# Output layer-norm statistics of a token-mixing stage: row sums taken with the residual, squares summed on ScalarE

### What is the reference?

```python
def _layernorm(x, axis=-1, eps=1e-05):
    m = jnp.mean(x, axis=axis, keepdims=True)
    v = jnp.var(x, axis=axis, keepdims=True)
    return (x - m) / jnp.sqrt(v + eps)

def reference(x, ctx_2048, L0_xattn_time_decay, ..., L0_ffn_W1, L0_ffn_W2):
    # y_t = (e1 * aa + e2 * v_t) / (e1 * bb + e2), with aa and bb decayed sums
    # of exp(k_t) * v_t and exp(k_t) over the tokens so far
    x = x + _L0_xattn_ref(8, 512, 1024, L0_xattn_time_decay, L0_xattn_time_first, _layernorm(x, axis=-1), ctx_2048)
    # top-2 of 4 experts by a gate, capacity 1024 tokens each, 1024 -> 4096 -> 1024, exact gelu
    x = x + _L0_ffn_ref(_layernorm(x, axis=-1), L0_ffn_Wg, L0_ffn_bg, L0_ffn_W1, L0_ffn_W2)
    return x
```

### Which lines change?

For batches 0 to 6 the 8 `bn_stats` and 4 `bn_aggr` of the output leave VectorE. The residual addition becomes a `scalar_tensor_tensor` that also leaves its row sum; two small operations turn the sums into minus the mean; ScalarE then squares each 128x1024 tile about the mean (`square`, in its loop steps 4 and 5, after `factor`) and accumulates the sum of squares. ScalarE's `seed` moves behind the squares of step 5, GpSimd's `refined(OUT)` from chunk 4 to chunk 5, and the first `normalise` from in front of `factor` in step 6 to behind it. On VectorE the residuals move up by one place and the input statistics of batch b + 2 are spread over three chunks. The last batch keeps the old way.

```diff
@@ -89,6 +89,10 @@
         rstd = sb("rstd", [P, 2, TT])
         shift = sb("shift", [P, 2, TT])
         lg_sb = sb("lg_sb", [P, E])
+        row_sum = sb("row_sum", [P, 2, 2, TT])
+        mean_of = sb("mean_of", [P, 2, 2, TT])
+        square_sum = sb("square_sum", [P, 2, TT])
+        squares = sb("squares", [P, 2, C], BF16)
 
         ps_dn = ps("ps_dn", [P, 2, 2, T])
         ps_y = ps("ps_y", [P, 2, HALF])
@@ -257,9 +264,15 @@
                     pool.wait_ge(refine, made[0])
 
                 seed, var_e, neg_mean, square, fix, half = (ln_tmp[:, side, k, tiles] for k in range(1, 7))
-                pool.wait_ge(mv_ready[side], b + 1 + part)
-                nc.gpsimd.tensor_scalar(var_e, mv[:, side, tiles, 1], LN_EPS, None, ALU.add)
-                step(nc.gpsimd.tensor_scalar(neg_mean, mv[:, side, tiles, 0], -1.0, None, ALU.mult))
+                if side == OUT and b != B - 1:
+                    neg_mean = mean_of[:, b % 2, 1, tiles]
+                    pool.wait_ge(squared, TT * (b + 1))
+                    pool.wait_ge(mean_ready, b + 1)
+                    step(nc.gpsimd.tensor_scalar(var_e, square_sum[:, b % 2, tiles], 1.0 / C, LN_EPS, ALU.mult, ALU.add))
+                else:
+                    pool.wait_ge(mv_ready[side], (1 if side == OUT else b + 1) + part)
+                    nc.gpsimd.tensor_scalar(var_e, mv[:, side, tiles, 1], LN_EPS, None, ALU.add)
+                    step(nc.gpsimd.tensor_scalar(neg_mean, mv[:, side, tiles, 0], -1.0, None, ALU.mult))
                 pool.wait_ge(seed_ready[side], b + 1 + part)
                 step(nc.gpsimd.tensor_tensor(square, seed, seed, ALU.mult))
                 step(nc.gpsimd.tensor_tensor(fix, square, var_e, ALU.mult))
@@ -277,7 +290,7 @@
                     quotient(b, c)
                     if b == 0 and c == 1:
                         refined(IN, 1)
-                    if b and c == 4:
+                    if b and c == 5:
                         refined(OUT, b - 1)
                     if b + 2 < B and c == 6:
                         refined(IN, b + 2)
@@ -297,9 +310,14 @@
 
             def seed(side, b, part=0, tiles=slice(0, TT)):
 
-                act.wait_ge(mv_ready[side], b + 1 + part)
-                nc.scalar.activation(ln_tmp[:, side, 0, tiles], mv[:, side, tiles, 1], ACT.Ln,
-                                     bias=eps[:, 0:1]).then_inc(log_done[side], 1)
+                if side == OUT and b != B - 1:
+                    act.wait_ge(squared, TT * (b + 1))
+                    nc.scalar.activation(ln_tmp[:, side, 0, tiles], square_sum[:, b % 2, tiles], ACT.Ln,
+                                         bias=eps[:, 0:1], scale=1.0 / C).then_inc(log_done[side], 1)
+                else:
+                    act.wait_ge(mv_ready[side], (1 if side == OUT else b + 1) + part)
+                    nc.scalar.activation(ln_tmp[:, side, 0, tiles], mv[:, side, tiles, 1], ACT.Ln,
+                                         bias=eps[:, 0:1]).then_inc(log_done[side], 1)
                 act.wait_ge(log_done[side], b + 1 + part)
                 nc.scalar.activation(ln_tmp[:, side, 1, tiles], ln_tmp[:, side, 0, tiles], ACT.Exp,
                                      scale=-0.5).then_inc(seed_ready[side], 1)
@@ -312,6 +330,14 @@
                     at_least(act, dn_t_ready, CC * (b - 1))
                 nc.scalar.activation(ek[:, b % 2, t], x_sb[:, b % XB, t], ACT.Exp, bias=shift[:, IN, t:t + 1],
                                      scale=rstd[:, IN, t:t + 1]).then_inc(ek_ready, 1)
+
+            def square(b, t):
+
+                act.wait_ge(mean_ready, b + 1)
+                at_least(act, squared, TT * b + t - 1)
+                at_least(act, ln_ready[OUT], b - 1)
+                nc.scalar.activation(squares[:, t % 2], x1_sb[:, t], ACT.Square, bias=mean_of[:, b % 2, 1, t:t + 1],
+                                     accum_out=square_sum[:, b % 2, t:t + 1]).then_inc(squared, 1)
 
             def reciprocal(b, c):
                 n = CC * b + c
@@ -366,8 +392,6 @@
                     after = (b, c + 1) if c + 1 < CC else (b + 1, 0)
                     if before[0] >= 0:
                         reciprocal(*before)
-                    if c == 5 and b:
-                        seed(OUT, b - 1)
                     if c == 7 and b + 2 < B:
                         seed(IN, b + 2)
                     if b == 0 and c == 2:
@@ -379,10 +403,17 @@
                             exp_k(1, c - 2)
                     elif c < TT and b + 1 < B:
                         exp_k(b + 1, c)
-                    if c in (6, 7) and b:
-                        normalise(b - 1, 2 * (c - 6))
+                    if c == 7 and b:
+                        normalise(b - 1, 2)
                     if before[0] >= 0:
                         factor(*before)
+                    if c in (4, 5) and b:
+                        square(b - 1, 2 * (c - 4))
+                        square(b - 1, 2 * (c - 4) + 1)
+                    if c == 5 and b:
+                        seed(OUT, b - 1)
+                    if c == 6 and b:
+                        normalise(b - 1, 0)
                     if c in (6, 7) and b:
                         normalise(b - 1, 2 * (c - 6) + 1)
                     if c == 7 and b and b != B - 1:
@@ -435,15 +466,15 @@
             def stats_of(side, src, t, h):
                 nc.vector.bn_stats(bn[:, side, t, h], src[:, t, h * HALF:(h + 1) * HALF]).then_inc(bn_done[side], 1)
 
-            def input_stats(b, h):
-                for t in range(TT):
+            def input_stats(b, h, tiles=range(TT)):
+                for t in tiles:
                     if h == 0:
                         dve.wait_ge(x_in[b % XB][t], 16 * (b // XB + 1))
                     stats_of(IN, x_sb[:, b % XB], t, h)
 
             def aggregate(side, b, tiles=range(TT)):
 
-                dve.wait_ge(bn_done[side], 2 * TT * b + TT + tiles[-1] + 1)
+                dve.wait_ge(bn_done[side], 2 * TT * (0 if side == OUT else b) + TT + tiles[-1] + 1)
                 for t in tiles:
                     last = nc.vector.bn_aggr(mv[:, side, t], bn[:, side, t].rearrange("p h s -> p (h s)"))
                 last.then_inc(mv_ready[side], 1)
@@ -478,8 +509,24 @@
                 if h == 0:
                     at_least(dve, z_ready, TT * (b - 1) + t + 1)
                 dve.wait_ge(yt_ready, 2 * TT * b + i + 1)
-                nc.vector.tensor_tensor(x1_sb[:, t, cols], x_sb[:, b % XB, t, cols], ps_y[:, i % 2],
-                                        ALU.add).then_inc(x1_ready, 1)
+                if b == B - 1:
+                    nc.vector.tensor_tensor(x1_sb[:, t, cols], x_sb[:, b % XB, t, cols], ps_y[:, i % 2],
+                                            ALU.add).then_inc(x1_ready, 1)
+                    return
+                at_least(dve, mean_ready, b - 1)
+                nc.vector.scalar_tensor_tensor(x1_sb[:, t, cols], x_sb[:, b % XB, t, cols], 1.0, ps_y[:, i % 2],
+                                               ALU.mult, ALU.add,
+                                               accum_out=row_sum[:, b % 2, h, t:t + 1]).then_inc(x1_ready, 1)
+
+            def mean(b):
+
+                at_least(dve, ln_ready[OUT], b - 1)
+                dve.wait_ge(x1_ready, 2 * TT * (b + 1))
+                nc.vector.tensor_tensor(mean_of[:, b % 2, 0], row_sum[:, b % 2, 0], row_sum[:, b % 2, 1],
+                                        ALU.add).then_inc(half_mean, 1)
+                dve.wait_ge(half_mean, b + 1)
+                nc.vector.tensor_scalar(mean_of[:, b % 2, 1], mean_of[:, b % 2, 0], -1.0 / C, None,
+                                        ALU.mult).then_inc(mean_ready, 1)
 
             def output_stats(b, h, tiles=range(TT)):
                 for t in tiles:
@@ -498,29 +545,30 @@
                 else:
                     input_stats(1, 0)
                 chunk(b, 1)
-                if b:
-                    output_stats(b - 1, 0)
-                else:
+                if b == 0:
                     input_stats(1, 1)
                     aggregate(IN, 1)
                 chunk(b, 2)
                 if b:
                     residual(b - 1, 1, 0)
                     residual(b - 1, 1, 1)
+                    residual(b - 1, 1, 2)
                 chunk(b, 3)
                 if b:
-                    residual(b - 1, 1, 2)
                     residual(b - 1, 1, 3)
+                    mean(b - 1)
                 chunk(b, 4)
-                if b:
-                    output_stats(b - 1, 1)
-                    aggregate(OUT, b - 1)
+                if b + 2 < B:
+                    input_stats(b + 2, 0, range(0, 2))
                 chunk(b, 5)
                 if b + 2 < B:
-                    input_stats(b + 2, 0)
+                    input_stats(b + 2, 1, range(0, 2))
+                    input_stats(b + 2, 0, range(2, 3))
                 chunk(b, 6)
                 if b + 2 < B:
-                    input_stats(b + 2, 1)
```

(6 more changed lines are left out.)

### Where does the old version spend its time?

One profiled execution on the slowest core, in us unless ns is written; L12 is line 12 of the kernel. 1 busy time (PEld: TensorE's weight loads), 2 busy tenths in 40 slices (PEclk: granted clock), 3 DMA queues, 4 the chain that ended last, 5 costly groups with the idle time before them and its releaser, 6 DMA issues.

```text
span 2983.3 us, 35190 instructions
## 1 busy us (share of the span) xinstructions
PE 2757.3 (92%) x12708; PEld 2310.0 (77%) x12708; DVE 2266.1 (76%) x2446; ACT 1384.2 (46%) x2009; POOL 1432.9 (48%) x961
## 2 busy tenths in 40 slices
PE   3577755999999999999999999999999999999997
PEld 2567744788888888888888888888888888888886
DVE  7999877876588877666778776666887766667774
ACT  5788733344454434444544344445443444444332
POOL 5989733335473343344633443446533433346333
PEclk9666767999999999999999999999999999999999
DMA  4444432456665456465754474566554744454435
GB/s 169 169 177 162 170 120 71 155 170 218 220 216 199 154 161 176 155 197 198 259 193 161 129 222 148 195 220 234 178 183 141 201 155 151 148 206 170 154 136 113
DMA packets 274649, 518.73 MB, mean 174 GB/s; under 512 B 15536, under 2 KB 124080, under 8 KB 271664
## 3 DMA queue, kind: packets, MB, share of 16 engines
q1 hardware_dynamic: 260512, 482.41, 46.8%
q0 software_dynamic: 13968, 34.08, 5.2%
HBM read 326.66 MB, written 189.79 MB: 173 GB/s over the span
## 4 chain that ended last, share of the span: by engine, by line
PE 80%; DVE 4%; issue 1%; POOL 0%; ACT 0%; DMA 0%; DVEq 0%; ACTq 0%; POOLq 0%
PE bank L1921 26%; PE bank L1923 26%; PE bank L1922 26%; DVE w_lo L1530 1%; DVE w_sum L1530 1%; PE bank L1914 1%; PE bank L1902 0%; DVE later_payload L1530 0%; DVE over L1530 0%; DVE counts L1573 0%; DVE hp L1530 0%; DVE later_hot L1530 0%; DVE x_lo L1530 0%; DMA raw<-z_rows,index 0%; POOL out_dram L1286 0%
## 5 line engine op out<-in xcount | busy, mean ns | idle before, releaser
L1921 PE MATMUL bank<-x_hi,w_hi 128*128 128x512 f32 x1792 | 701.2, 391 | 4.7 <-DVE hp L1530 3.4
L1923 PE MATMUL bank<-x_hi,w_lo 128*128 128x512 f32 x1792 | 697.7, 389 | 0.0
L1922 PE MATMUL bank<-x_lo,w_hi 128*128 128x512 f32 x1792 | 697.2, 389 | 0.0
L1921 PE MATMUL bank<-v_hi,h_hi 128*128 128x512 f32 x1792 | 697.1, 389 | 0.0
L1922 PE MATMUL bank<-v_lo,h_hi 128*128 128x512 f32 x1792 | 697.1, 389 | 0.0
L1923 PE MATMUL bank<-v_hi,h_lo 128*128 128x512 f32 x1792 | 697.1, 389 | 0.0
L1530 DVE TENSOR_TENSOR h_lo<-h_lo,h_hi 128x1024 fp32r<-128x1024 f32 x224 | 343.2, 1532 | 200.5 <-ACT h_hi L1354 200.1
L1354 ACT CAST h_hi<-h_lo 128x1024 fp32r<-128x1024 f32 x224 | 235.6, 1052 | 537.8 <-DMA h_lo<-h_rows 530.5
L1921 PEld LDWEIGHTS bank<-x_hi,w_hi 128*128 128x128 f32 x1792 | 336.4, 188 | 77.2 <-ACT w_hi L1330 4.4
L1923 PEld LDWEIGHTS bank<-x_hi,w_lo 128*128 128x128 f32 x1792 | 336.4, 188 | 70.5
L1922 PEld LDWEIGHTS bank<-v_lo,h_hi 128*128 128x128 f32 x1792 | 336.4, 188 | 70.1
(11 more groups left out here) (207 smaller groups left out, 4124.6 us busy)
## 6 DMA issues: line engine op xcount, KB each, us to landing
h_lo<-h_rows SPq DMA_DIRECT2D x224, 512.0 KB, 4.1
raw<-in_L_ffn_W_dram SPq DMA_DIRECT2D x64, 1024.0 KB, 5.4
h_rows<-hs SPq DMA_DIRECT2D x64, 1024.0 KB, 4.4
b<-in_L_ffn_W_dram SPq DMA_DIRECT2D x120, 512.0 KB, 6.1
h_rows<-hp SPq DMA_DIRECT2D x64, 768.0 KB, 3.4
x_lo<-x_cols SPq DMA_DIRECT2D x21, 1024.0 KB, 8.2
x_sb<-in_x_dram SPq DMA_DIRECT2D x32, 512.0 KB, 4.7
v_sb<-in_ctx_dram SPq DMA_DIRECT2D x32, 512.0 KB, 9.4
```

Source lines behind the costliest of these rows:

```text
L1921: nc.tensor.matmul(out, lh, rh, start=first, stop=False, skip_group_check=True)
L1922: nc.tensor.matmul(out, lh, rl, start=False, stop=False, skip_group_check=True)
L1923: return nc.tensor.matmul(out, ll, rh, start=False, stop=stop, skip_group_check=True)
```

### What were the times without the change?

| | before |
|---|---|
| time, median of 3 runs | 2986.4 us (2985.9 to 2986.43) |
| the profiled execution: time, span | 2985.0 us, 2983.3 us |
| busy over the whole span: TensorE, VectorE, ScalarE, GpSimd | 92%, 76%, 46%, 48% |
| starts of chunk 0's quotient on GpSimd in four batches that follow each other | 122.73, 168.92, 214.28, 261.18 us |
| starts of the quotients of one batch, chunks 0 to 7 | 122.73, 128.66, 133.53, 139.40, 145.26, 150.82, 156.81, 162.83 us |

### What happened to the run time?

The kernel now needs 1.2% more time.

The changed kernel takes 3021.44 us (median of 4 runs, 3016.97 to 3025.17) where the kernel before takes 2986.41 us: the ratio is 1.0116, with a 95% interval of 1.0098 to 1.0134. It is slower by 35 us. The forecast was 3014 us, in a range of 2995 to 3032.

The account below looks back on a forecast made before the run. The ScalarE-GpSimd ring was taken to set the pace too: 5.7 us more in chunks 3 to 5 less 1.3 gives 4.4 in each of 7 batches, 31 us, about 28 after accumulation and slack: 3014 us, range 2995 to 3032.

Parts of the forecast that it names:

- The squares' place: ScalarE, chunks 3 and 4: two squares behind the factor take 2.4 us against about 0.8 to 1.2 us of GpSimd slack.
- The 32.7 us of idle time: ScalarE's idle time ahead of the factor, claimed as 32.7 us in the stretch; squares behind the factor do not fill it.
- The order in chunk 5: Chunk 5: GpSimd refines before it weighs and both normalises wait behind it, 2.3 us more.
- The estimates for chunks 3 and 4: Token mixing: 1.2 us more for chunk 3, and 2.2 us more for chunk 4 from squares and seed.
- What is freed on VectorE: VectorE: statistics and aggregations leave, perhaps 1 us returns for sums and mean, some 4.5 us a batch freed.
- What comes back: At the batch's edge: a lighter VectorE may give back some 1.3 us.
- The sum: Token mixing: 4.4 us more in each of 7 batches, 31 us, adjusted to about 28 us.
- for slack: The whole forecast: something added for the accumulation, less something for slack, took 31 us to about 28 us.
- The strongest way to the other side: ScalarE: squares mostly fit its idle time, batch falls to GpSimd's 43.3 us, 20 us off, 2966 us; faster 0.12.

Follow-up runs that it names:

- the kernel with the early refining: The changed kernel with GpSimd's refining ahead of the quotient of chunk 5 and the first normalise ahead of the factor, squares kept: 3007.91 us, ratio 1.0082.
- the kernel with the light VectorE: The kernel before with output statistics of batches 0 to 6 over 32 of 512 columns of each half: 2983.27 us against 2984.45, ratio 0.9997.

### Why was the prediction right, and where a term of it was off?

**The cause.** The changed kernel took 3021.44 us where the kernel before takes 2986.41. In token mixing ScalarE and GpSimd pass each chunk to and fro: reciprocal (ScalarE), quotient (GpSimd), factor (ScalarE), reciprocal of the next chunk. The change put work into that ring. Two squares behind the factor, in chunks 3 and 4, lengthened these from 5.86 and 5.56 us to 7.10 and 7.68. In chunk 5 the refining (GpSimd's small steps from the sum of squares to the scale and shift of the norm) moved behind the quotient, with both of ScalarE's normalises waiting behind it, and the chunk went from 5.99 to 8.18 us. The three grew by 5.6 us in each of the five middle batches, by 4.3 in the first and by 6.6 in the last of the seven. With the squares shrunk to 4 columns, the refining put ahead of the quotient and the first normalise ahead of the factor, all else of the change kept, the kernel took 2987.17 us against 2987.08 of the kernel before, a ratio of 1.0006 (0.9993 to 1.0018). So the squares' length in the ring and the order in chunk 5 are the loss, to within what can be measured.

**The squares' place, not their amount.** The prediction held that ScalarE's idle time lies ahead of the factor and that squares behind the factor do not fill it. With one square of two moved ahead of the factor, the same work took 3005.6 us, so about 14 us of the loss went away, and both chunks became shorter by 1.1 us, a square's length. The squares alone, added to the kernel before with nothing taken away, made it 18.9 us longer from the first quotient to the last. This was right. The 32.7 us of idle time that the prediction names belong to 190 us and not to one stretch of 46 us; ScalarE idles about 9 us in a batch, and the argument needs no more.

**The order in chunk 5.** The prediction gave 2.3 us to the refining behind the quotient, with both normalises behind it; the chunk grew by 2.19 us. With squares of 4 columns only, chunk 5 still took 8.19 us and the kernel 3003.75 us; with the refining and the first normalise moved forward and full squares it took 5.99 us and the kernel 3007.91. How the 2.19 us divide is read from the trace alone: 0.97 us of waiting for the refining, and about 1.2 us for the normalise that went from in front of the factor to behind it. No run has one without the other. The estimates for chunks 3 and 4, 1.2 and 2.2 us, came out at 1.24 and 2.12. This was right.

**What is freed on VectorE.** The prediction said 4.5 us a batch. This term was wrong: VectorE's busy time in a batch went from 43.16 to 42.97 us (in the mean of three batches from 43.3 to 42.9). The statistics and aggregations that left it had been 5.3 us, about as forecast, but the two small mean operations, forecast with the sums at about 1 us, took 3.9 us together in this batch (1.32 and 2.27 us in the mean of four), most of it waiting (last section). Each residual now also carries an accumulator read of 0.08 us. It hardly changed the outcome, because VectorE does not set the pace of a batch: with 3.2 to 3.9 us a batch truly taken off it in the kernel before, the time was 2983.27 us against 2984.45, no difference that can be measured.

**What comes back.** The prediction let a lighter VectorE give back 1.3 us at the edge of each batch; measured are 5.55 - 5.02 = 0.5 us. What it did not name is the last batch, whose chunk 2 fell from 8.01 to 4.86 us. It fell to 4.85 to 4.87 us in all six kernels in which VectorE's output statistics were taken off or shortened, and stood at 7.33 us where only squares were added. So the work on VectorE did lengthen the time there, once, by 3.15 us.

**The sum.** The loss in a batch is 5.0 us in place of the 4.4 of the sum. From the first quotient to the last the profiled execution is 32.9 us longer: chunks 3 to 5 grew by 38.8 us in all, and 5.9 came back. The prediction had 31 us and took 3 more off "for slack", for which it gives no row; without that step it would have been nearer. The last part of token mixing, which the prediction took as unchanged, was 9.0 us longer in the profiled execution; how much of the median's 35 us that is, one profiled execution of each kernel can't tell. That 3014 us lie within 7 us of the measured 3021.44 is the right mechanism and the right size of the terms for chunks 3, 4 and 5; that the errors in the rest, some up and some down, stayed this small is partly luck.

**The strongest way to the other side**, squares that fit into ScalarE's idle time so that the batch falls to what GpSimd needs, did not come. The idle time was there (2.38 and 1.41 us ahead of the two factors), but on the wrong side of the factor. Even with the squares shrunk to 4 columns the batch stayed at 47.93 us, and at 46.48 with the refining moved forward too, where the prediction set 43.3, a figure that it does not work out.

### What carries over to other kernels?

Where engines hand a tile round in a ring, ask of each added instruction on which side of a hand-over it stands. Here a square ahead of the wait was hidden in it, and behind it every microsecond over the partner's slack was paid in each round. A share of 43 us in 46 does not make an engine the bottleneck; the intervals of one recurring instruction, set side by side before and after, show which rounds grew and by how much. And when work is moved off an engine, look at what is left in its place: its busy time in one round, before and after, is the check.

### What did the runs show of the hardware that was not expected?

**A small VectorE operation waits for a whole GpSimd one.** The timeline of the changed kernel around the mean operations:

```profile
188.27 2.37 POOL L246 TENSOR_TENSOR dn<-dn,recip 128x1024 f32<-128x1024 f32 x1 [0.32 <-ACT recip L349]
...
189.03 1.62 DVE L525 TENSOR_TENSOR mean_of<-row_sum 128x4 f32<-128x4 f32 x1
...
190.60 2.34 POOL L240 TENSOR_TENSOR v_sb<-ek,v_sb 128x1024 f32<-128x1024 f32 x1
...
190.69 2.28 DVE L528 TENSOR_SCALAR mean_of<-mean_of 128x4 f32<-128x4 f32 x1
```

The sum of the two row sums, 128x4 elements, starts at 189.03 and ends at 190.65, with the quotient on GpSimd (190.64); the scaling starts at 190.69, just behind the weighing (190.60), and ends at 192.97, 0.03 us after it. In each of the seven batches one or both took 1.05 to 2.29 us and ended within 0.03 us of a GpSimd instruction. The other two took 0.16 and 0.17 us: a sum that started together with the quotient (both at 137.41), and a scaling that ran while GpSimd was idle. The residual with its operand in PSUM took 0.68 us, in the same stretches, with and without the change. The Trainium skill, "SBUF — State Buffer", in its summary of rules for kernel authors, says that when VectorE is in a 2-port mode, or has two SBUF inputs while GpSimd reads SBUF, the second one to issue "fully blocks" until the first finishes. The trace agrees for the sum, which has two inputs in SBUF: in the six batches where a quotient had started before it, it ended with that quotient, which kept its 2.36 us. The scaling has one input; whether it ran in a 2-port mode no run here shows.

**The clock at the end of token mixing.** From the last quotient to the first operation of the feed-forward part 172 matmuls run in every kernel. In the view of busy time by stretch (TensorE's matmuls first, the granted clock third from the end), of before, of the change, and of the kernel with the early refining:

```profile
392.12:417.87 25.75, 23.65 (x172) 22.99 (x172) 17.57 (x30) 11.41 (x19) 6.49 (x17) 0.79 0.60 239
```

```profile
424.38:459.17 34.79, 33.57 (x172) 32.91 (x172) 17.50 (x30) 11.60 (x19) 6.50 (x17) 0.55 0.45 177
```

```profile
410.86:436.58 25.72, 23.66 (x172) 23.00 (x172) 17.54 (x31) 11.40 (x19) 6.47 (x17) 0.79 0.60 240
```

At a granted clock of 0.79 of full speed this part takes 25.7 us, at 0.55 it takes 34.8 us; full speed is 2.4 GHz, and 0.50 of it is the lower level of 1.2 GHz. The other kernels lie between or at the slow end: 28.5 us at 0.71 and 0.70, 31.6 at 0.61, 34.8 at 0.59 and 0.55. The kernel with the light VectorE had a batch as short as before and yet 31.6 us here. So this part differs by up to 9 us between the eight profiled executions, and the longer ones are those with the lower clock. It may be a source of the spread between runs, 8 us over 4 runs of the changed kernel and 13 over 13 of the kernel before; no run separates it. Whether the change makes the low clock more frequent stays open: each kernel has one profiled execution.
